# Tile 3's low pairs and layers 1 and 2 in two halves of 64 samples

## What was changed

Tile 3's low pairs are moved in two sets of six DMAs of 64 samples each, each set issued when its half of `Zlow` is written (`low_copied`). Layer 1 and layer 2 of tile 3 run on 64 columns at a time, in the order layer 1 of the first half, layer 2 of the first half, layer 1 of the second half, layer 2 of the second half; the ReLUs behind them are halved too. Layer 3 stays whole. Tiles 0 to 2 are as before.

```diff
@@ -104,7 +104,7 @@
               ("layer2", 1, 0), ("rows", 3, 2), ("layer3", 1, 0), ("layer1", 2, 0), ("layer1", 2, 1), ("rows", 3, 3),
               ("layer2", 2, 0)]
     steps += [("gram", 3, 0), ("layer3", 2, 0), ("gram", 3, 1), ("layer1", 3, 0), ("layer1", 3, 1), ("layer2", 3, 0),
-              ("layer3", 3, 0)]
+              ("layer1", 3, 2), ("layer2", 3, 1), ("layer3", 3, 0)]
     return steps
 
 
@@ -142,11 +142,11 @@
     return t == TILES - 1 and u % 2 == 1
 
 
-def units_ready(t, u):
-
-    if by_both(t, u):
-        return u // 2 + 1
-    return t + 1 + (u // 2 if t == TILES - 1 else 0)
+def units_ready(t, u, h=0):
+
+    if t < TILES - 1:
+        return t + 1
+    return BLOCKS // 2 * h + u // 2 + 1 + (0 if by_both(t, u) else TILES - 1)
 
 
 def by_scalar(k):
@@ -242,15 +243,28 @@
-        def low_stars(queue, t, quadrants, moved):
-
-            queue.wait_ge(low_dve, HALVES * (t + 1))
-            queue.wait_ge(low_act, HALVES * (t + 1))
+        def low_stars(queue, t, quadrants, moved, samples):
+
             queue.wait_ge(zt_ready, 1)
             for g in quadrants:
                 n = LOW_ROWS[g]
-                queue.dma_start(Zt[PAD * g + LOW_AT[g]:PAD * (g + 1), :, t * P:(t + 1) * P],
-                                Zlow[0:n, t % 2, n - CHUNKS:n, :]).then_inc(moved, 16)
+                queue.dma_start(Zt[PAD * g + LOW_AT[g]:PAD * (g + 1), :, t * P + samples.start:t * P + samples.stop],
+                                Zlow[0:n, t % 2, n - CHUNKS:n, samples]).then_inc(moved, 16)
+
+        def small_stars(queue, t, moved, samples):
+
+            for n, at in enumerate(SMALL_AT):
+                queue.dma_start(Zt[at:at + 1, n:SMALL, t * P + samples.start:t * P + samples.stop],
+                                Zlow[n:n + 1, t % 2, n:SMALL, samples]).then_inc(moved, 16)
+
+        def half(h):
+
+            return slice(h * P // HALVES, (h + 1) * P // HALVES)
+
+        def low_copied(queue, halves):
+
+            queue.wait_ge(low_dve, halves)
+            queue.wait_ge(low_act, halves)
 
...
-            for t in range(TILES):
-                low_stars(sp, t, range(QUADS - (SHARED_MOVES if t == TILES - 1 else 0)), low_in[t])
-                for n, at in enumerate(SMALL_AT):
-                    sp.dma_start(Zt[at:at + 1, n:SMALL, t * P:(t + 1) * P],
-                                 Zlow[n:n + 1, t % 2, n:SMALL, :]).then_inc(low_in[t], 16)
+            for t in range(TILES - 1):
+                low_copied(sp, HALVES * (t + 1))
+                low_stars(sp, t, range(QUADS), low_in[t], slice(0, P))
+                small_stars(sp, t, low_in[t], slice(0, P))
                 if t:
                     result(t - 1)
+            for h in range(HALVES):
+                low_copied(sp, HALVES * (TILES - 1) + h + 1)
+                low_stars(sp, TILES - 1, range(QUADS - SHARED_MOVES), low_in_last[0][h], half(h))
+                small_stars(sp, TILES - 1, low_in_last[0][h], half(h))
+            result(TILES - 2)
             result(TILES - 1)
...
-            low_stars(nc.gpsimd, TILES - 1, range(QUADS - SHARED_MOVES, QUADS), low_in_pool)
+            for h in range(HALVES):
+                low_copied(pool, HALVES * (TILES - 1) + h + 1)
+                low_stars(nc.gpsimd, TILES - 1, range(QUADS - SHARED_MOVES, QUADS), low_in_last[1][h], half(h))
 
...
-            def from_dense(t, u):
-
-                nc.tensor.matmul(l1_block(t, u), w1_sb[:, CHUNKS, u * P:(u + 1) * P], XT[:, t * P:(t + 1) * P, 0],
-                                 start=True, stop=False)
-
-            def from_pairs(t, u):
+            def from_dense(t, u, samples=slice(0, P)):
+
+                nc.tensor.matmul(l1_block(t, u)[:, samples], w1_sb[:, CHUNKS, u * P:(u + 1) * P],
+                                 XT[:, t * P + samples.start:t * P + samples.stop, 0], start=True, stop=False)
+
+            def from_pairs(t, u, samples=slice(0, P)):
 
                 for c in range(CHUNKS):
-                    last = nc.tensor.matmul(l1_block(t, u), w1_sb[:, c, u * P:(u + 1) * P],
-                                            Zt[:, c, t * P:(t + 1) * P], start=False, stop=c == CHUNKS - 1)
+                    last = nc.tensor.matmul(l1_block(t, u)[:, samples], w1_sb[:, c, u * P:(u + 1) * P],
+                                            Zt[:, c, t * P + samples.start:t * P + samples.stop], start=False,
+                                            stop=c == CHUNKS - 1)
                 return last
 
             pe.wait_ge(ident_ready, 1)
@@ -391,14 +412,34 @@
                     pe.wait_ge(gram_act, HALVES * TILES - 1)
                     pe.wait_ge(tp_empty, banks)
                     for u in range(BLOCKS):
-                        from_dense(t, u)
+                        from_dense(t, u, half(0))
                 elif kind == "layer1" and t == TILES - 1:
-                    pe.wait_ge(gram_dve, HALVES * TILES)
-                    pe.wait_ge(gram_act, HALVES * TILES)
-                    pe.wait_ge(low_in[t], 16 * (MOVES - SHARED_MOVES))
-                    pe.wait_ge(low_in_pool, 16 * SHARED_MOVES)
+                    h = i - 1
+                    if h:
+                        pe.wait_ge(h1_ready, units_ready(t, BLOCKS - 2, h - 1))
+                        pe.wait_ge(h1_act, units_ready(t, BLOCKS - 1, h - 1))
+                        for u in range(BLOCKS):
+                            from_dense(t, u, half(h))
+                    pe.wait_ge(gram_dve, HALVES * t + h + 1)
+                    pe.wait_ge(gram_act, HALVES * t + h + 1)
+                    pe.wait_ge(low_in_last[0][h], 16 * (MOVES - SHARED_MOVES))
+                    pe.wait_ge(low_in_last[1][h], 16 * SHARED_MOVES)
                     for u in range(BLOCKS):
-                        from_pairs(t, u).then_inc(l1_full, 1)
+                        from_pairs(t, u, half(h)).then_inc(l1_full, 1)
+                elif kind == "layer2" and t == TILES - 1:
+                    if i == 0:
+                        pe.wait_ge(y_ready, t)
+                        pe.wait_ge(gram_dve, HALVES * TILES)
+                        pe.wait_ge(gram_act, HALVES * TILES)
+                    else:
+                        pe.wait_ge(h2_ready, PIECES * t + i)
+                        pe.wait_ge(h2_act, i)
+                    for v in range(PIECES):
+                        for u in range(BLOCKS):
+                            pe.wait_ge(h1_act if by_both(t, u) else h1_ready, units_ready(t, u, i))
+                            last = nc.tensor.matmul(l2_block(t, v)[:, half(i)], w2_sb[:, u, v * P:(v + 1) * P],
+                                                    h1[:, u, half(i)], start=u == 0, stop=u == BLOCKS - 1)
+                    last.then_inc(l2_full, 1)
...
                             tp[:, banks % 2, 0:n * P].rearrange("p (n b) -> p b n", n=n)).then_inc(tp_empty, 1)
                     banks += 1
-                elif kind == "layer1" and t == TILES - 1 and i == 1:
-                    act.wait_ge(l2_full, t)
+                elif kind == "layer1" and t == TILES - 1 and i >= 1:
+                    if i == 1:
+                        act.wait_ge(l2_full, t)
                     for u in range(1, BLOCKS, 2):
-                        act.wait_ge(l1_full, t + 1 + u)
-                        nc.scalar.activation(h1[:, u, :], l1_block(t, u), ACT.Relu).then_inc(h1_act, 1)
+                        act.wait_ge(l1_full, t + BLOCKS * (i - 1) + 1 + u)
+                        nc.scalar.activation(h1[:, u, half(i - 1)], l1_block(t, u)[:, half(i - 1)],
+                                             ACT.Relu).then_inc(h1_act, 1)
                 elif kind == "layer2" and t == TILES - 1:
-                    act.wait_ge(w2_in, 2 * 16)
-                    act.wait_ge(l3_full, t)
-                    act.wait_ge(l2_full, t + 1)
-                    nc.scalar.activation(h2[:, 1, :], l2_block(t, 1), ACT.Relu,
+                    if i == 0:
+                        act.wait_ge(w2_in, 2 * 16)
+                        act.wait_ge(l3_full, t)
+                    act.wait_ge(l2_full, t + i + 1)
+                    nc.scalar.activation(h2[:, 1, half(i)], l2_block(t, 1)[:, half(i)], ACT.Relu,
                                          bias=tail_sb[:, 0, 1:2]).then_inc(h2_act, 1)
 
...
                               range(SAMPLES - ACT_SAMPLES), low_dve).then_inc(gram_dve, 1)
                     halves += 1
-                elif kind == "layer1" and i == 1:
-                    if t:
+                elif kind == "layer1" and i >= 1:
+                    if t and i == 1:
                         dve.wait_ge(l2_full, t)
                     if t < TILES - 1:
                         dve.wait_ge(l1_full, t + 1)
                         nc.vector.tensor_scalar(h1[:], l1[:], 0.0, None, ALU.max).then_inc(h1_ready, 1)
                     else:
                         for u in range(0, BLOCKS, 2):
-                            dve.wait_ge(l1_full, t + 1 + u)
```

(24 more changed lines are left out.)

## The program it belongs to

```python
T = jnp.concatenate([dense[:, None, :], embs], axis=1)      # 512 x 27 x 128
Z = jnp.einsum('bnd,bmd->bnm', T, T)
z = Z[:, iu0, iu1]                                          # pairs above the diagonal: 351
h = jnp.concatenate([z, r_dense], axis=1)
h = jnp.maximum(h @ W_top1 + b_top1, 0.0)                   # 479 -> 512
h = jnp.maximum(h @ W_top2 + b_top2, 0.0)                   # 512 -> 256
y = h @ W_top3                                              # 256 -> 1
```

## Where the time went without the edit

| | before |
|---|---|
| time, median of 3 runs (lowest to highest) | 166.38 us (165.08 to 167.4) |
| the profiled execution's own time | 160.94 us |
| its span | 159.1 us |
| mean granted TensorE clock | 0.861 of full |
| PE busy | 111.1 us (70%), 988 matmul records |
| DVE, ACT, POOL busy | 71.6, 68.7, 73.4 us |

### Its profile

The page is one execution under the profiler, slowest core; times in us unless marked ns, Lnnn a source line. Parts: engine busy times, 40 slices in busy tenths (PEclk is TensorE's granted clock), DMA queues, the critical chain, the costliest instruction groups (busy, mean ns, idle before and its releaser), DMA issues.

```text
span 159.1 us, 2670 instructions
## 1 busy us (share of the span) xinstructions
PE 111.1 (70%) x988; PEld 92.7 (58%) x988; DVE 71.6 (45%) x186; ACT 68.7 (43%) x151; POOL 73.4 (46%) x74
## 2 busy tenths in 40 slices
PE   6897998999999973222110101797989999897393
PEld 6763785778877852111000001797969988885392
DVE  4998998979979300000000000659325730158011
ACT  3547978899998330000000000589234631137010
POOL 2778887877878777777777770000000000003000
PEclk9999999999999999655555555579999999999879
DMA  4959797987793122111222220000000000000000
GB/s 117 322 154 324 190 306 246 255 274 234 169 376 109 38 61 55 49 49 49 58 58 49 49 49 16 0 10 10 15 0 4 13 6 0 4 2 11 8 2 0
DMA packets 7889, 14.89 MB, mean 94 GB/s; under 512 B 2442, under 2 KB 4164, under 8 KB 7748
## 3 DMA queue, kind: packets, MB, share of 16 engines
q1 hardware_dynamic: 5476, 9.98, 19.5%
q0 software_dynamic: 2112, 4.22, 10.4%
q10 hardware_dynamic: 288, 0.52, 1.1%
HBM read 14.47 MB, written 0.00 MB: 91 GB/s over the span
## 4 chain that ended last, share of the span: by engine, by line
PE 37%; issue 27%; DMA 11%; DVE 9%; ACT 9%; SPq 4%; ACTq 0%; another core or an unknown queue 0%; DVEq 0%
PE gr L384 11%; DMA table<-small 6%; PE l L332 5%; PE l L427 4%; PE l L326 4%; PE l L367 3%; PE l L369 3%; SPq L252 3%; DMA ids_bc<-ids_oh 3%; DVE hot L581 3%; DVE t_lo L566 2%; DMA Zt<-Zlow 2%; ACT apart L485 2%; PE tp L355 2%; ACT XT L519 2%
## 5 line engine op out<-in xcount | busy, mean ns | idle before, releaser
L315 POOL DMA_INDIRECT rows<-tbl,idx x64 | 71.3, 1113 | 22.3 <-issue 19.2
L384 PE MATMUL gr<-XT 128*64 128x52 f32 x512 | 23.7, 234 | 34.5 <-issue 34.5
L384 PEld LDWEIGHTS gr<-XT 128*64 128x64 f32 x512 | 20.7, 150 | 38.0 <-issue 37.6
L367 PE MATMUL l<-hot,t_hi 128*128 128x512 f32 x88 | 35.8, 406 | 3.0 <-ACT hot L495 1.9
L369 PE MATMUL l<-hot,t_lo 128*128 128x512 f32 x88 | 34.4, 391 | 0.0
L581 DVE TENSOR_SCALAR hot<-ids_bc,rownum 128x512 fp32r<-128x512 int32 x74 | 31.1, 482 | 3.3 <-PE l L369 2.8
L448 DVE COPY Zlow<-gr 14x224 f32<-14x224 f32 x16 | 6.1, 381 | 51.8 <-remote 46.6
L448 ACT COPY Zlow<-gr 14x224 f32<-14x224 f32 x16 | 5.7, 354 | 49.5 <-remote 42.4
L252 POOL DMA_DIRECT2D Zt<-Zlow x2 | 1.2, 622 | 50.6 <-DVE Zlow L448 50.6
L367 PEld LDWEIGHTS l<-hot,t_hi 128*128 128x128 f32 x88 | 16.5, 188 | 11.1 <-issue 4.9
L369 PEld LDWEIGHTS l<-hot,t_lo 128*128 128x128 f32 x88 | 16.6, 188 | 2.5
(11 more groups left out here) (42 smaller groups left out, 77.0 us busy)
## 6 DMA issues: line engine op xcount, KB each, us to landing
ids_bc<-ids_oh SPq DMA_DIRECT2D x10, 256.0 KB
table<-small SPq DMA_DIRECT2D x4, 640.0 KB
table<-small SPq DMA_DIRECT2D x4, 512.0 KB, 5.9
rows<-tbl,idx POOLq DMA_INDIRECT x64
w_sb<-w SPq DMA_DIRECT2D x1, 1024.0 KB
w_sb<-w SPq DMA_DIRECT2D x1, 512.0 KB
table<-small ACTq DMA_DIRECT2D x1, 320.0 KB
table<-small SPq DMA_DIRECT2D x1, 320.0 KB
```

What stands on the lines that cost most here:

```text
L315: nc.gpsimd.indirect_dma_start(rows[:, t, place - FIRST, :], None, tbls[f], bass.IndirectOffsetOnAxis(ap=idx[:, t, f:f + 1], axis=0)).then ...
L367: nc.tensor.matmul(lookup_bank(i), t_hi[:, i % PARTS, c * D:(c + 1) * D], hot[:, k % HOTS, :], start=c == 0, stop=False)
L384: last = nc.tensor.matmul(gr[PAD * s:PAD * (s + COUPLE), halves % HALVES, q, 0:COUPLE * FIELDS], XT[:, b:b + COUPLE, :].rearrange("d s n - ...
```

## Timing with the edit

New time over old: 1.0569, so slower.

| | before | after |
|---|---|---|
| time, median | 163.18 us (160.62 to 174.24, 10 runs) | 173.82 us (169.16 to 183.89, 10 runs) |
| ratio, 95% interval | | 1.0569 [1.0485, 1.0654] |
| the profiled execution's own time | 160.94 us | 177.71 us |
| its span | 159.1 us | 175.9 us |
| mean granted TensorE clock | 0.861 | 0.799 |

The profiled execution after also reached tile 3's last copy 6.5 us later than the one before, behind long waits in the one-hot stage (where rows of the small tables are picked by matmuls); the last line of the table is free of them. In it the last stretch is 21.0 - 10.7 = 10.3 us longer.

The account below looks back on a forecast made before the run. A chain of single steps bounds the kernel: tile 3's last copies, four DMAs, then TensorE's layers. Layer 2 would end at 153.3 in place of 156.08; less some 1.3 for clock and waits, 166.4 - 1.5 = 164.9 us, range 163.0 to 167.5.

Parts of the forecast that it names:

- The moves would bring the first pairs forward, and the second set would queue behind the first, at a cost of 0.5 us.: Tile 3's low pairs ahead of layer 1: first set lands near 146.8 us, second near 150.0, 0.5 later than now.
- A record with 64 moving columns would take 0.055 to 0.065 us, half of one with 128.: Tile 3's layers 1 and 2: moving columns set a matmul record's price, so it halves from 0.11 us.
- The clock should fall less, since the wait is shorter.: TensorE around tile 3's pairs: half the work fills the wait; remaining clock fall and waits between halves together some 1.3 us.
- The strongest case against the forecast: Tile 3's layers: loading 128 weight columns costs 0.11 us a record however few columns move; layer 2 ends at 157.1, time 167.4.

## Afterwards

### Why the prediction was wrong

The forecast was 1.5 us faster than a kernel before of 166.4 us: 164.9 us, in a range of 163.0 to 167.5. The kernel before came out at 163.18 us over ten runs and the changed one at 173.82, ratio 1.0569 [1.0485, 1.0654].
**The moves would bring the first pairs forward, and the second set would queue behind the first, at a cost of 0.5 us.** Right. The last copy of tile 3's products into `Zt`, the input of layer 1, is the mark here, and the last stretch runs from its end to the end of the last copy of `y`. The first pairs (the part of layer 1 that reads those products) began 0.17 us behind the last copy into `Zt` and not 2.81 us behind it, a gain of 2.6 us. With the moves alone in two sets the pairs of the whole tile started 3.2 us behind that copy, 0.4 later than before, and the time was 1.0122 [0.9929, 1.0315] of the time before.

**A record with 64 moving columns would take 0.055 to 0.065 us, half of one with 128.** This term was mis-sized. With the full clock kept through the layers, by eight extra matmuls in the wait ahead of them, twelve pair records of 64 columns took 1.34 us, 0.111 each. With every half's columns moved twice, 128 columns, twelve took 1.34 us as well once the clock was full. Both have 128 weight columns to load for each record. Halving the moving columns saved nothing, and halving the tile doubled the records. That the loading is the limit is argued from this and not isolated by a run. The Trainium skill, page "TensorE: Matmul & The Clock Gate", section "LDWEIGHTS (loading the stationary operand)", has the load take the weight columns divided by 1.2 in ns, whatever the contraction, which for 128 gives an estimate of 107 ns. The 0.111 us of the traces at the full clock agrees; at the low clock a record took 0.213 us, twice that. My evidence for the half price was the gram, 0.032 us a record: it has 64 weight columns, so it said nothing of a record with 128. The strongest case against the forecast, as the prediction gave it, had just this price of 0.11 us for every record, and came to 1.0 us more and 167.4 us; even so it left out the clock.

**The clock should fall less, since the wait is shorter.** This is the step that failed by most: 1.3 us were set aside for what was left of the fall and for waits between the halves together. No waits came between them, and the low clock cost 9.5 us. The clock fell all the same, after a wait of 1.7 us, and with the columns moved twice even after 0.8 us. And it did not come back: 19 us of unbroken work on 64 columns stayed at 0.50. With every half's 64 columns moved twice, 128 in all, and the same records, order and waits, it came back 3.4 us after its fall; the last stretch went from 21.0 to 14.1 us and the time from 1.0569 to 1.0141 of the time before. The Trainium skill's same page, "Part 1: The HAM clock gate", has matmul activity release the throttle. With 128 columns the traces agree; the trace of the change does not: PE is busy the whole of those 19 us at 0.50. TensorE was busy without a break in both kernels, and they differ only in the columns that move behind each weight load.

**The sum.** From the last copy into `Zt` to the end of `y` the kernel before takes 10.7 us and the changed one 21.0. With the wait filled by eight extra matmuls, whose pairs begin 0.1 us later than the change's, it takes 11.5. So the changed kernel spends 9.5 us on the low clock: the 88 records at 0.102 us more are 9.0, and layer 3's four records, 1.03 us in place of 0.61, are 0.4. The other 0.8 closes as a sum: 48 more records at 0.111 are 5.3 us, less the 2.6 of the earlier start, less 1.9 for the low clock that the 24 pair records had before and that filling avoids (4.55 - 24 x 0.111). The kernel with the columns moved twice closes too: 11.5, and 1.7 for 3.4 us at half the clock, and 0.8 since its eight dense records took 0.22 us each, are 14.0 of the 14.1 measured.

**The whole times.** Two of them bear the stretch out. With the columns moved twice, the ratio is 0.0428 below the change's, 6.9 us, as much as the stretch is shorter. With the layers in halves but the moves in one set as before, the profiled execution took 172.62 us, 12.4 above the fastest run of the kernel before, and its stretch is 12.9 us longer.

**What stays open.** The whole time of the kernel with eight matmuls in the wait does not bear it out: it was 168.85 us, ratio 1.0462 [1.0331, 1.0593], not the 164 that 0.8 us more would give, and even its fastest run took 167.24. So no run shows that filling the wait gives the lost time back. Its profiled execution reached tile 3's last copy 11 us later than the kernel before, after waits of up to 20 us in an earlier stage (the lookup of the small tables by matmuls) on something that the profile doesn't name. The change's profiles came to it 6.5 and 11.6 us later, and that of a kernel with two wide matmuls in the wait 12 us later. The change measured again on another chip was at 1.0791 [1.0664, 1.0918], and its profile was the one that came 11.6 us late. The kernel before has long runs too, of 174.24 and 175.79 us, without a trace of them. Whether the changed programs draw more of these waits was not tried. Of the low clock two things were shown, the first in two traces: with the wait filled it did not fall, and with 128 columns it came back. What exactly made it fall after 0.8 us of standing still was not isolated.

### What to carry to other kernels

Before cutting a matmul's moving columns in half, price a record by its weight load: with 128 weight columns in f32, 64 and 128 moving columns cost the same 0.111 us here, so cutting in halves doubles the matmul time and pays only where it fills an idle gap that is longer than what it adds. Then look at the granted clock ahead of the stretch: short-column work that begins at 1.2 GHz may stay there to the end, 9.5 us here, although the row of PE is full. Streaming more columns was then cheaper than streaming fewer (1.0141 against 1.0569 of the time before); work in the wait shortened the last stretch too, from 21.0 to 11.5 us, but the whole time only to 1.0462. Read the cost of one record in a trace from a stretch with the same weight shape and the clock beside it, not from another shape.

### What the runs showed of the hardware

- Work on 64 moving columns neither lost the full clock in 10 us nor won it back in 19 us: the clock was in the state in which it began. Work on 128 won it back, in the kernel before and with the columns moved twice 3.4 us after the fall.
- Moving twice the columns made the end of the kernel 6.9 us shorter (21.0 to 14.1 us).
- Moving columns that lie 128 bytes apart, as in `XT[:, :, 0]`, cost about twice as much at the full clock: two matmuls of 512 took 3.44 us, 0.86 a record, where four times the 0.111 of 128 adjacent columns would be 0.44. The dense part of layer 1 on 128 columns shows the same, 0.88 us for four records with the columns moved twice, 0.22 each. On 64 such columns it took 0.45 for four, 0.11 each.
- Two sets of small DMAs on one queue don't overlap in their issue: the second set's first DMA was issued at 145.88 us, straight behind the last of the first set (issued from 145.20 on, 0.56 us), though the low pairs it moves were ready at 145.34.
